# Second operands of three VectorE instructions moved from SBUF to PSUM in a two-layer graph attention kernel

### Which function is being tuned?

```python
# layer 0: 4 heads of 24
h = (x @ W).reshape(N, HEADS, HEAD_DIM)
a_src = jnp.einsum('nhd,hd->nh', h, att_src)
a_dst = jnp.einsum('nhd,hd->nh', h, att_dst)
e = jax.nn.leaky_relu(a_src[src] + a_dst[dst], SLOPE)
m = jax.ops.segment_max(e, dst, num_segments=N)
e = jnp.exp(e - m[dst])
denom = jax.ops.segment_sum(e, dst, num_segments=N)
alpha = e / denom[dst]
out = jax.ops.segment_sum(alpha[:, :, None] * h[src], dst, num_segments=N)
# then: projection, residual, two layer norms give the x of layer 1
# layer 1: 8 heads of 12
src = K_h[src_idx]
dest = Q_h[dst_idx]
score = src * dest / jnp.sqrt(jnp.asarray(D, x.dtype))
score = score * E                      # E = edge_attr @ We + be
score = jnp.exp(jnp.clip(score.sum(-1, keepdims=True), -5.0, 5.0))
msg = V_h[src_idx] * score
wV = jax.ops.segment_sum(msg, dst_idx, num_segments=N)
Z = jax.ops.segment_sum(score, dst_idx, num_segments=N)
h_out = wV / (Z + 1e-06)
```

### What does the change do?

The compare constants `iota_now` and `wcol_now` leave SBUF for one PSUM tile, `ps_c`, where they are also advanced. ScalarE computes each exponential twice: first into PSUM (`ps_exp`), which VectorE's multiply for `msg` reads, then into `msg` itself, for TensorE. The eight PSUM banks are shared out anew: `ps_acc` is one tile instead of two, and `ps_z` (layer 0) and `ps_o` (layer 1) share a bank with `ps_t`. On VectorE the add into `acc` now stands ahead of the `msg` multiply. Layer 0 is shown; layer 1 is changed in the same way.

```diff
-        ps_acc = [ps(f"ps_acc{n}") for n in range(PAR)]
-        ps_t, ps_z = ps("ps_t"), ps("ps_z")
-        ps_own = [ps_t, ps_z]
+        ps_acc, ps_t, ps_exp, ps_c = ps("ps_acc"), ps("ps_t"), ps("ps_exp"), ps("ps_c")
+        ps_z = ps_t
         ps_k = [ps(f"ps_k{h}") for h in range(HALF)]
+        ps_own = [ps_t, ps_k[0]]
...
                 def slot(k, it, p, base, rounds, has):
                     act.wait_ge(score_done, base + (k + PAR + 1))
+                    act.wait_ge(msg_done, base + (k + RING))
+                    act.activation(ps_exp[:, 0:QUAD * H0].rearrange("p (j h) -> p j h", j=QUAD), sc_c[:, k % PAR, :, :], ACT.Exp).then_inc(exp_done, 1)
                     act.wait_ge(sum_done, base + (k - PAR + HOTS + 1))
-                    act.activation(msg[:, k % PAR, :, D:ACC0], sc_c[:, k % PAR, :, :], ACT.Exp).then_inc(exp_done, 1)
+                    act.activation(msg[:, k % PAR, :, D:ACC0], sc_c[:, k % PAR, :, :], ACT.Exp).then_inc(exp_kept, 1)
...
                         pe.wait_ge(msg_done, base + (n + RING + 1))
+                        pe.wait_ge(exp_kept, base + (n + 1))
                         pe.wait_ge(acc_done, base + (n + 1))
                         for j in range(QUAD):
-                            ins = pe.matmul(ps_acc[n % PAR][0:ACC0, 0:WIN], msg[:, n % PAR, j, :], hot[:, n % HOTS, j, :],
+                            ins = pe.matmul(ps_acc[0:ACC0, 0:WIN], msg[:, n % PAR, j, :], hot[:, n % HOTS, j, :],
                                             start=(j == 0), stop=(j == QUAD - 1))
...
-                dve.sem_inc(acc_done, PAR)
+                dve.sem_inc(acc_done, 1)
                 dve.sem_inc(score_done, PAR)
-                dve.tensor_copy(s.iota_now[:, :], s.iota[:, :]).then_inc(pass_set, 1)
-                dve.tensor_copy(s.wcol_now[:, :], s.wcol[:, :]).then_inc(pass_set, 1)
+                dve.tensor_copy(ps_c[:, 0:WIN], s.iota[:, :]).then_inc(pass_set, 1)
+                dve.tensor_copy(ps_c[:, WIN:WIN + 1], s.wcol[:, :]).then_inc(pass_set, 1)
...
-                        dve.tensor_tensor(hot_t[:, n % PAR, :], dst_b[:, n % FEED, :], s.wcol_now[0:K3, 0:1].to_broadcast([K3, GE]),
+                        dve.tensor_tensor(hot_t[:, n % PAR, :], dst_b[:, n % FEED, :], ps_c[0:K3, WIN:WIN + 1].to_broadcast([K3, GE]),
                                           ALU.is_equal).then_inc(hot_t_done, 1)
                         dve.wait_ge(sum_done, base + (n + 1))
-                        dve.tensor_tensor(hot[:, n % HOTS, :, :], across(s.iota_now[:, :], QUAD),
+                        dve.tensor_tensor(hot[:, n % HOTS, :, :], across(ps_c[:, 0:WIN], QUAD),
                                           over(s.rel[:, bass.ds(it * RING + n, 1), :].rearrange("p o j -> p (o j)"), WIN),
                                           ALU.is_equal).then_inc(hot_done, 1)
-                    if has(0):
-                        dve.wait_ge(exp_done, base + (k + 1))
-                        dve.tensor_tensor(msg[:, par, :, 0:D].rearrange("p j (h e) -> p j h e", e=D0),
-                                          got[:, k % RING, :, 0:D].rearrange("p j (h e) -> p j h e", e=D0),
-                                          over(msg[:, par, :, D:ACC0], D0), ALU.mult).then_inc(msg_done, 1)
                     if has(-1):
...
                         dve.wait_ge(sum_done, base + (n + HOTS + 1))
-                        dve.wait_ge(acc_done, base + (n + PAR))
+                        dve.wait_ge(acc_done, base + (n + 1))
                         dve.tensor_tensor(acc[0:ACC0, bass.ds(b, WIN)], acc[0:ACC0, bass.ds(b, WIN)],
-                                          ps_acc[n % PAR][0:ACC0, 0:WIN], ALU.add).then_inc(acc_done, 1)
+                                          ps_acc[0:ACC0, 0:WIN], ALU.add).then_inc(acc_done, 1)
+                    if has(0):
+                        dve.wait_ge(exp_done, base + (k + 1))
+                        dve.tensor_tensor(msg[:, par, :, 0:D].rearrange("p j (h e) -> p j h e", e=D0),
+                                          got[:, k % RING, :, 0:D].rearrange("p j (h e) -> p j h e", e=D0),
+                                          over(ps_exp[:, 0:QUAD * H0].rearrange("p (j h) -> p j h", j=QUAD), D0), ALU.mult).then_inc(msg_done, 1)
```

More of the change, by code:

```diff
@@ L684, in edge_phase0 @@
             sem("hot_t_done"), sem("hot_done"), sem("dst_done"), sem("score_done"), sem("exp_done"))
+        exp_kept = sem("exp_kept")
         msg_done, sum_done, acc_done = sem("msg_done"), sem("sum_done"), sem("acc_done")
@@ L739, in _ @@
                 act.wait_ge(prep, 6)
+                act.activation(ps_exp[0:NP, 0:z.NBK * H0].rearrange("q (b h) -> q b h", h=H0), own_s[:, :, :], ACT.Exp).then_inc(own_exp, 1)
                 act.activation(own[:, :, D:ACC0], own_s[:, :, :], ACT.Exp).then_inc(own_exp, 1)
@@ L798, in _ @@
                     pe.wait_ge(own_done, 1)
+                    pe.wait_ge(own_exp, 2)
                     if n >= PAR:
@@ L879, in _ @@
                                   s.tab0[:, :, 0:D].rearrange("p b (h e) -> p b h e", e=D0),
-                                  over(own[:, :, D:ACC0], D0), ALU.mult).then_inc(own_done, 1)
+                                  over(ps_exp[0:NP, 0:z.NBK * H0].rearrange("q (b h) -> q b h", h=H0), D0),
+                                  ALU.mult).then_inc(own_done, 1)
                 regs = [dve.alloc_register(f"node_at0_{k}") for k in range(RING)]
@@ L928, in node @@
                     if k == 1:
-                        dve.wait_ge(acc_done, at + PAR)
+                        dve.wait_ge(acc_done, at + 1)
                         held(dve, nobody)
@@ L973, in passed @@
                 def passed(p, at, wi):
-                    dve.wait_ge(acc_done, at + PAR)
-                    dve.tensor_scalar(s.iota_now[:, :], s.iota_now[:, :], float(WIN), None, ALU.add).then_inc(pass_set, 1)
-                    dve.tensor_scalar(s.wcol_now[:, :], s.wcol_now[:, :], float(WIN), None, ALU.add).then_inc(pass_set, 1)
+                    dve.wait_ge(acc_done, at + 1)
+                    dve.tensor_scalar(ps_c[:, 0:WIN + 1], ps_c[:, 0:WIN + 1], float(WIN), None, ALU.add).then_inc(pass_set, 2)
                 dve.sem_inc(v1_done, 1)
@@ L1010, in edge_phase1 @@
         ps_attr = [ps(f"ps_attr{n}") for n in range(PAR)]
-        ps_acc = [ps(f"ps_acc{n}") for n in range(PAR)]
-        ps_dst, ps_e, ps_t, ps_o = ps("ps_dst"), ps("ps_e"), ps("ps_t"), ps("ps_o")
+        ps_acc, ps_dst, ps_e, ps_t = ps("ps_acc"), ps("ps_dst"), ps("ps_e"), ps("ps_t")
+        ps_o, ps_exp, ps_c = ps_t, ps("ps_exp"), ps("ps_c")
         pass_set = sem("pass_set")
@@ L1071, in slot @@
                         act.wait_ge(score_done, base + (k + 1))
+                        act.wait_ge(msg_done, base + (k + RING))
+                        act.activation(ps_exp[:, 0:QUAD * H1].rearrange("p (j h) -> p j h", j=QUAD), sc_c[:, k % PAR, :, :], ACT.Exp).then_inc(exp_done, 1)
                         act.wait_ge(sum_done, base + (k - PAR + HOTS + 1))
-                        act.activation(msg[:, k % PAR, :, D:ACC1], sc_c[:, k % PAR, :, :], ACT.Exp).then_inc(exp_done, 1)
+                        act.activation(msg[:, k % PAR, :, D:ACC1], sc_c[:, k % PAR, :, :], ACT.Exp).then_inc(exp_kept, 1)
                     if has(2):
@@ L1134, in slot @@
                         pe.wait_ge(msg_done, base + (n + RING + 1))
+                        pe.wait_ge(exp_kept, base + (n + 1))
                         pe.wait_ge(acc_done, base + (n + 1))
                         for j in range(QUAD):
-                            ins = pe.matmul(ps_acc[n % PAR][0:ACC1, 0:WIN], msg[:, n % PAR, j, :], hot[:, n % HOTS, j, :],
+                            ins = pe.matmul(ps_acc[0:ACC1, 0:WIN], msg[:, n % PAR, j, :], hot[:, n % HOTS, j, :],
                                             start=(j == 0), stop=(j == QUAD - 1))
@@ L1204, in slot @@
                         dve.wait_ge(sum_done, base + (n + HOTS + 1))
-                        dve.wait_ge(acc_done, base + (n + PAR))
+                        dve.wait_ge(acc_done, base + (n + 1))
                         dve.tensor_tensor(acc[0:ACC1, bass.ds(b, WIN)], acc[0:ACC1, bass.ds(b, WIN)],
-                                          ps_acc[n % PAR][0:ACC1, 0:WIN], ALU.add).then_inc(acc_done, 1)
+                                          ps_acc[0:ACC1, 0:WIN], ALU.add).then_inc(acc_done, 1)
+                    if has(0):
+                        dve.wait_ge(exp_done, base + (k + 1))
+                        dve.tensor_tensor(msg[:, par, :, 0:D].rearrange("p j (h e) -> p j h e", e=D1),
+                                          got[:, k % RING, :, D:2 * D].rearrange("p j (h e) -> p j h e", e=D1),
+                                          over(ps_exp[:, 0:QUAD * H1].rearrange("p (j h) -> p j h", j=QUAD), D1), ALU.mult).then_inc(msg_done, 1)
                     if k == 0:
@@ L1269, in build @@
         s.rel = sb("rel", [P, z.G, QUAD])
-        s.iota_now = sb("iota_now", [P, WIN])
```

(1 more changed line is left out.)

### What does the profiler show before the change?

How to read it: one execution, slowest core, us unless ns; L and a number is a source line. 1 busy time by engine, 2 the same in 40 slices (tenths; PEclk the granted TensorE clock), 3 DMA queues, 4 the chain that set the end, 5 groups by cost and what they waited for, 6 DMA issues and landing times. The chain is left out here.

```text
span 2244.6 us, 36119 instructions
## 1 busy us (share of the span) xinstructions
PE 1502.4 (67%) x8119; PEld 1313.6 (59%) x8119; DVE 1415.2 (63%) x4271; ACT 512.3 (23%) x1183; POOL 1652.6 (74%) x1675
## 2 busy tenths in 40 slices
PE   4434444444444444444459999999999999999997
PEld 3433333333333333333348888888788788888886
DVE  4455565555555555555546776776777777777766
ACT  2212132222222221221311222222222222222222
POOL 2777777777777777777737777777777777777775
PEclk8555555555555555555555555555555555555555
DMA  5433333333333333333335555555555555555553
GB/s 126 78 65 75 74 72 78 73 72 78 72 70 78 71 73 76 73 76 73 65 101 145 145 143 149 140 144 148 144 142 145 143 148 146 144 146 145 140 149 83
DMA packets 231213, 241.81 MB, mean 108 GB/s; under 512 B 98234, under 2 KB 203994, under 8 KB 231162
## 3 DMA queue, kind: packets, MB, share of 16 engines
q0 software_dynamic: 66560, 126.20, 24.9%
q1 hardware_dynamic: 153544, 103.21, 18.1%
q10 hardware_dynamic: 11057, 11.87, 1.6%
HBM read 227.15 MB, written 13.96 MB: 107 GB/s over the span
## 5 line engine op out<-in xcount | busy, mean ns | idle before, releaser
L1041 POOL DMA_INDIRECT got<-T,idx x832 | 821.1, 987 | 280.9 <-issue 280.9
L711 POOL DMA_INDIRECT got<-T,idx x832 | 823.2, 989 | 275.7 <-issue 275.7
L821 PE MATMUL ps_acc<-hot,msg 128*100 128x40 f32 x1664 | 323.6, 370 | 594.8 <-DVE msg L911 594.8
L821 PEld LDWEIGHTS ps_acc<-hot,msg 128*100 128x100 f32 x1664 | 293.0, 282 | 613.6 <-DVE msg L911 613.6
L1128 PE MATMUL ps_e<-w_e,attr_t 97*128 97x96 f32 x1664 | 414.2, 431 | 17.2 <-DVE prod_e L1175 12.4
L1128 PEld LDWEIGHTS ps_e<-w_e,attr_t 97*128 97x128 f32 x1664 | 374.0, 330 | 39.9 <-issue 39.2
L1137 PE MATMUL ps_acc<-hot,msg 128*104 128x40 f32 x1664 | 326.2, 372 | 11.9 <-DVE msg L1197 4.7
L1137 PEld LDWEIGHTS ps_acc<-hot,msg 128*104 128x104 f32 x1664 | 307.3, 290 | 42.4 <-DVE msg L1197 41.9
L889 DVE TENSOR_TENSOR sc_a<-got,ps_dst 128x16 f32<-128x16 f32 x208 | 35.6, 171 | 397.4 <-DMA got<-T,idx 392.5
L1171 DVE TENSOR_TENSOR prod<-got,ps_dst 128x384 f32<-128x384 f32 x208 | 115.1, 553 | 250.9 <-DMA got<-T,idx 250.1
L1114 PE MATMUL ps_attr<-cst,attr 128*96 128x128 f32 x832 | 222.4, 423 | 12.6 <-DMA attr<-in_edge_attr_dram 12.6
(11 more groups left out here) (158 smaller groups left out, 1610.9 us busy)
## 6 DMA issues: line engine op xcount, KB each, us to landing
dst_b<-REL SPq DMA_DIRECT2D x416, 120.0 KB
attr<-in_edge_attr_dram SPq DMA_DIRECT2D x208, 192.0 KB
got<-T,idx POOLq DMA_INDIRECT x1664, 2.7
T<-kv ACTq DMA_DIRECT2D x25, 187.5 KB
win<-QT SPq DMA_DIRECT2D x208, 22.5 KB
QT<-q_t ACTq DMA_DIRECT2D x25, 140.6 KB
win<-DT SPq DMA_DIRECT2D x208, 1.9 KB
out_dram<-y ACTq DMA_DIRECT2D x25, 93.8 KB
```

The source lines that it names most:

```text
L711: pool.indirect_dma_start(got[:, g % RING, j, :], None, d.T0, bass.IndirectOffsetOnAxis(ap=s.idx[:, g, j:j + 1], axis=0)).then_inc(gathere ...
L821: ins = pe.matmul(ps_acc[n % PAR][0:ACC0, 0:WIN], msg[:, n % PAR, j, :], hot[:, n % HOTS, j, :], start=(j == 0), stop=(j == QUAD - 1))
L1041: pool.indirect_dma_start(got[:, g % RING, j, :], None, d.T1, bass.IndirectOffsetOnAxis(ap=s.idx[:, g, j:j + 1], axis=0)).then_inc(gathere ...
```

### What were the times without the change?

| | value |
|---|---|
| time, median of three | 2253.78 us |
| profiled execution: its own time, its span | 2246.52 us, 2244.6 us |
| POOL (GpSimd) busy | 1652.6 us, 74% |
| PE (TensorE) busy | 1502.4 us, 67% |
| DVE (VectorE) busy | 1415.2 us, 63% |
| ACT (ScalarE) busy | 512.3 us, 23% |
| PE in the slices of layer 0, of layer 1 | 0.4, 0.9 or more |
| PE clock granted in the two loops | 0.5 of full speed |
| DVE `hot_t`, one (512 elements a partition) | 690 ns |
| DVE `hot`, one (160 elements) | 319 ns |
| DVE `msg`, one (384 elements) | 550 to 552 ns |
| DVE add into `acc`, one (40 elements) | 188 to 189 ns |
| ACT exponentials, one | 221 and 229 ns |

### What was expected?

The prediction took GpSimd's gathers to bound both loops. Of 32 us freed in layer 0 it kept 29, of 31 in layer 1 about 25: 54 us together, giving 2200 us, range 2180 to 2242 at 8 in 10.

### What happened to the run time?

Faster: a run takes 3.1% less time than it did.

The changed kernel takes 2181.64 us (median; 2181.16 to 2183.49), against 2252.36 us for the kernel before in the same runs: a ratio of 0.9688, 95% interval 0.9655 to 0.9720, or 71 us faster (63 to 78 by the interval). The profiled execution's span fell from 2244.6 to 2179.3 us; the granted clock stayed at 0.51 of full speed, the lower of the two levels.

The account below looks back on a forecast made before the run.

Parts of the forecast that it names:

- GpSimd sets the pace: Both loops: they run at the pace of GpSimd's 1664 gathers, 987 and 989 ns each with about 0.3 us between.
- A gather is held while VectorE runs an instruction with both inputs in SBUF: Both loops: GpSimd is held soon after a gather's start until that instruction ends; freeing it gains 32 and 31 us.
- hot_t is the main holder: Layer loops: the prediction saw one gather of 1.26 us begin under hot_t, and gave hot_t no separate share.
- VectorE's lengths would not change: VectorE in both loops: instructions keep their lengths with a PSUM operand, as prod_e takes 0.55 us for 384 elements.
- The rest of the change is harmless: VectorE's slots: the earlier add into acc delays msg by up to 0.19 us; the single ps_acc's wait is already met.
- The rival of the prediction: Holding has another cause, nothing is gained, and the later msg costs up to 21 us in layer 1, 2275 us; slower 0.06.
- The second exponential: ScalarE in both layers: the added exponential lies on an engine that is idle most of the time.
- A gather without holding takes 0.95 us: Both loops: the mean gather of 988 ns holds about 0.95 us of work and 38 ns of holding.
- TensorE would take part of layer 1's gain: Layer 1: 41.9 us of slack before the sum, which the later msg eats into, leaves about 25 of 31 us.
- Instructions left with two SBUF inputs take 3 us of layer 0: Layer 0: node instructions that still read SBUF twice make the gain 3 us less.

### Why was the prediction right, and which terms were mis-sized?

The forecast was 2200 us, 2180 to 2242; the measured 2181.64 us lies at the fast edge of that. The gain of 71 us comes from GpSimd's gathers. With one operand of each of `hot_t`, `hot`, `msg` and `own` (a multiplication of 5.16 us at the start of layer 0) in PSUM, the mean of the 1664 gathers fell from 988 to 948 ns, 67.4 us in all, and the two loops, which run at the gathers' pace, became 67.7 us shorter. The rest, 3 us, is within the interval of the measured gain, 63 to 78 us.

**GpSimd sets the pace.** Right. The prediction read this from gathers that followed each other at 0.3 us with nothing awaited, while VectorE waited 250 us for their rows. After the change the idle time ahead of the gathers is still 556 us, and the loops shrank by the gathers' own shortening.

**A gather is held while VectorE runs an instruction with both inputs in SBUF.** Right, and shown by putting operands back. With only the constant of `hot_t` back in SBUF the gathers returned to 986 and 987 ns and the kernel to 2248 us beside 2258 us for the kernel before; with `hot` and `msg` put back instead, 959 and 970 ns and 2209 us. With the constant in SBUF a gather that began 0.06 us into `hot_t` took 1.43 us; with it in PSUM one that began 0.10 us in took 0.95 us. The instant matters: in the kernel before, each of the 266 gathers that began well inside a `hot_t` was long by what was left of it less 0.12 to 0.13 us, and in the changed kernel none of 269 such was long. The Trainium skill, "SBUF — State Buffer", section "Who interferes with whom", says that a VectorE instruction with two SBUF inputs contends with a GpSimd instruction that reads SBUF, as the second input comes through a read interface that both share; the 1.43 and 0.95 us agree. The same section tells of a probe in which `tensor_tensor` did not stall DMAs that GpSimd prepares, and infers that this needs the write interface only; for these indirect gathers, whose row numbers lie in SBUF, the measurement says otherwise.

**hot_t is the main holder.** The prediction had only seen it hold. Put back alone it lost 61 of the 71 us, `hot` and `msg` together 22 us. In the trace of the kernel before, each gather can be laid to what VectorE ran 0.12 us after the gather's start: of 72 us above 0.945 us a gather, 47 fall to `hot_t`, 16 to `hot` and `msg` and 4.3 to `own`, which the prediction did not name. `hot_t` is the longest of those in the slots, 0.69 us. From 100 us on it was running 0.12 us after the start of 294 gathers, in 416 slots; its share of the loops' time, 13%, would give about 220. That VectorE starts a slot when gathered rows land, and so meets the gathers at the same place again and again, is a likely reason and was not tested.

**VectorE's lengths would not change.** Right: `hot_t` 683 to 685 ns after 690, `hot` 317 to 318 after 319, `msg` 548 to 550 after 550 to 552.

**The rest of the change is harmless.** Right as to its size: with the operands of `hot_t`, `hot` and `msg` back in SBUF and the new order, the single sum tile, the shared banks and the exponentials for `own` in PSUM kept, the kernel took 2251 us beside 2258 us, a ratio of 0.9978 (0.9967 to 0.9990). The rival of the prediction, that the long gathers have another cause and the later `msg` costs up to 21 us, is out with it. The second exponential was not free of waits: VectorE's wait for ScalarE ahead of `msg` rose from 11.8 to 66.2 us over both layers, off the path.

**A gather without holding takes 0.95 us.** This term was mis-sized by 5 ns: such gathers take 0.945 us (the median of all gathers is 0.946 us before and 0.945 after). Over 832 gathers that is 4 us a layer, so the holding in the kernel before was 37 us in layer 0 and 35 us in layer 1, where the prediction had 32 and 31.

**TensorE would take part of layer 1's gain.** This term was mis-sized too: 6 us of the 31 were forecast as lost to TensorE, and none was. The prediction saw 41.9 us of slack in front of TensorE's sum and a later `msg` eating into it. Layer 1's gathers got 34.2 us shorter, and its loop 34.3 us. Ahead of the four groups of weight loads, for the edge features, the sum, the turning of the features and the destination fetch, TensorE had 39.9 + 42.4 + 34.5 + 66.3 = 183.1 us idle before, and 23.1 + 37.9 + 34.4 + 58.0 = 153.4 us after. The rows of the kernel before, then those of the changed one:

```profile
L1128 PEld LDWEIGHTS ps_e<-w_e,attr_t 97*128 97x128 f32 x1664 | 374.0, 330 | 39.9 <-issue 39.2
L1137 PEld LDWEIGHTS ps_acc<-hot,msg 128*104 128x104 f32 x1664 | 307.3, 290 | 42.4 <-DVE msg L1197 41.9
L1114 PEld LDWEIGHTS ps_attr<-cst,attr 128*96 128x96 f32 x832 | 161.1, 219 | 34.5 <-issue 30.3
L1122 PEld LDWEIGHTS ps_dst<-win,hot_t 120*128 120x128 bf16 x832 | 78.4, 135 | 66.3 <-issue 58.4
```

```profile
L1137 PEld LDWEIGHTS ps_e<-w_e,attr_t 97*128 97x128 f32 x1664 | 376.0, 331 | 23.1 <-issue 22.4
L1147 PEld LDWEIGHTS ps_acc<-hot,msg 128*104 128x104 f32 x1664 | 308.8, 290 | 37.9 <-DVE msg L1215 37.5
L1123 PEld LDWEIGHTS ps_attr<-cst,attr 128*96 128x96 f32 x832 | 161.1, 220 | 34.4 <-issue 30.2
L1131 PEld LDWEIGHTS ps_dst<-win,hot_t 120*128 120x128 bf16 x832 | 85.8, 140 | 58.0 <-issue 46.9
```

Of the 30 us that TensorE gave up only 4.5 came from in front of the sum; 25 came from the edge features and the destination fetch, out of idle time told as issue, which the prediction had not counted. That a later `msg` shows in front of the sum is right: with `hot_t`, `hot` and `msg` put back and the new order kept the wait there was 58.1 us, where it was 41.9 us, and layer 1's loop was 3 us longer, which its gathers' 3 us account for.

**Instructions left with two SBUF inputs take 3 us of layer 0.** About right: 30 gathers of layer 0 still last over 1.0 us in the changed kernel, 4.4 us too long in all, as under the sum of `x_sb` and `ln_b`. Of the 37 us of holding in layer 0 the gathers lost 33.2, of which 4.3 are the one gather under `own`.

Added up, the prediction's 29 + 25 = 54 us were 33.2 + 34.2 = 67.4 us of gathering: 8 to 9 us more from the length of a free gather, 6 us more from TensorE, and less than 1 us a layer the other way from what stayed held.

### What carries over to other kernels?

Where GpSimd's indirect gathers set the pace, look at the spread of one gather's length and not at its mean: lay the long ones beside what VectorE ran when they began. If that has two SBUF inputs, one small operand moved to PSUM may free the gather, here at no cost in the length of VectorE's instructions, and the longest such instruction that recurs with the gathers comes first. In the kernel before, one free gather took 0.945 us, one that began 0.05 us into `hot_t` 1.47 us, and the one under `own`, which runs once, 5.21 us. Moving a function's first use on ScalarE behind another wait can also move its table load; see below.

### What did the runs show of the hardware that was not expected?

VectorE waits longer for ScalarE now, 48.7 us ahead of `msg` in layer 0 where it was 10.4, and 17.5 where it was 1.4 in layer 1. ScalarE alternates between square root and exponential, and each switch loads a table, 1.28 us. The kernel before, in layer 0 (timeline, ScalarE and the clip that it waits for):

```profile
703.20 0.20 ACT L756 ACTIVATE dev_root<-dev 125x2 f32<-125x2 f32 x1 [2.38 <-DVE dev L628]
703.42 1.28 ACT L750 ACT_TABLE_LOAD   x1
...
704.18 0.24 DVE L896 TENSOR_SCALAR sc_c<-sc_d 128x16 f32<-128x16 f32 x1
...
704.71 0.22 ACT L750 ACTIVATE msg<-sc_c 128x16 f32<-128x16 f32 x1
```

The changed kernel, ScalarE and then VectorE at the same place of a turn:

```profile
719.73 1.28 ACT L752 ACT_TABLE_LOAD   x1 [2.00 <-DVE sc_c L903]
721.02 0.19 ACT L752 ACTIVATE ps_exp<-sc_c 128x16 f32<-128x16 f32 x1
```

```profile
719.46 0.17 DVE L903 TENSOR_SCALAR sc_c<-sc_d 128x16 f32<-128x16 f32 x1
...
721.24 0.56 DVE L928 TENSOR_TENSOR msg<-got,ps_exp 128x384 f32<-128x384 f32 x1 [0.68 <-ACT ps_exp L752]
```

Before, the load started 0.02 us after the square root, while ScalarE still waited for the scores. Now it starts when they are there and `msg` waits 0.68 us for it. The idle time ahead of these table loads rose from 1.7 to 70.2 us in layer 0 and from 4.1 to 45.3 us in layer 1, and in the two runs with the exponential into PSUM left out of the slots it is back at 1.7 and 1.8 us in layer 0, 4.4 and 3.7 us in layer 1. The new wait, for the `msg` of the slot before, came in with that exponential; that it is what moves the load behind the scores was not tried. It is off the path here, because GpSimd sets the pace.
